# A branch hint ahead of the jump over the further feed-forward steps

## The chip, the cores and the metric

The kernel runs on one core of a Trainium2 chip. The metric is the device time of one execution in microseconds; before the change its median over 3 runs was 369.95 us.

## The reference

Four layers with residuals on x (1024 rows of 128 features) and a context of 6404 rows:

```python
x = x + softmax_attention(layernorm(x), ctx)
x = x + ffn0(layernorm(x))                  # below
x = x + linear_attention(layernorm(x), ctx) # 16 heads, layernorms of q, k, v and the output
x = x + experts(layernorm(x))               # 16 experts, top 4, one shared
```

The second layer repeats a masked feed-forward step up to three times and stops when its choice of features brings too little that is new:

```python
def step(carry):
    xc, active, history, done = carry
    h = relu((xc @ Wm.T) * active)                 # 1536 features, 512 active
    x_new = h @ Wp.T
    ck = relu(mean(x_new) @ Wc1.T) @ Wc2.T
    new_mask = top_512(softmax(ck))
    combined = clip(history + new_mask, 0, 1)
    novelty = sum(combined - history) / 512
    # if done: keep everything; otherwise take x_new, new_mask, combined
    done = done or novelty < 0.7
```

## The kernel before

Each engine has its own instruction stream, and semaphores order them. Features lie on the partitions, the 1024 rows along the free axis in two halves of 512. After the softmax attention the first feed-forward step runs, and the layer normalisation that follows it is begun at once, as if no further step came. Meanwhile VectorE and TensorE count how many of the chosen features are new; VectorE writes the outcome into `go_on` and raises `verdict`. TensorE, ScalarE and VectorE each wait for `verdict`, load `go_on` into a register and jump over the code of steps two and three where it is not positive, which is so with these inputs. Behind the jump TensorE multiplies the normalised y by `w_q` for the linear attention, half by half, and ScalarE and VectorE normalise the product.

Of the kernel before, what the change touches and what calls it, by code (L numbers as in the profile page):

```python
# [22 lines left out]
ALU = mybir.AluOpType  # L23
ACT = mybir.ActivationFunctionType
AX_X = mybir.AxisListType.X
AX_XY = mybir.AxisListType.XY

P = 128
# [3 lines left out]
NH = L // HALF  # L32
# [15 lines left out]
FULL = 1536  # L48
# [25 lines left out]
def build(nc, t):  # L74
    ctx = ExitStack()
    with ctx:
# [253 lines left out]
        def half(j):  # L330
            return slice(j * HALF, (j + 1) * HALF)
# [198 lines left out]
        def _(act):  # L530
# [6 lines left out]
            def chain_on(signal):  # L537
                count = [0]

                def link(ins):  # L540

                    count[0] += 1
                    ins.then_inc(signal, 1)
                    act.wait_ge(signal, count[0])
                return link
# [9 lines left out]
            def layer_norm(k, mid, var, eps, bias=None, sems=ln_main, link=link, gap=1):  # L555
                ln_sq, ln_r = ln_scratch(k)
                mid_s, sqd_s, var_s, rst_s, _, start_s = sems
                nth = NH * k if sems is ln_main else 0
                def squares(j):
                    act.wait_ge(mid_s, nth + j + 1)  # L560
                    if bias is None:
                        a.activation(ln_sq[:, half(j)], ps[:, mid + gap * j, :], ACT.Square).then_inc(sqd_s, 1)
                    else:
                        a.activation(ln_sq[:, half(j)], ps[:, mid + gap * j, :], ACT.Square, bias=bias[:]).then_inc(sqd_s, 1)

                def root(j):
                    act.wait_ge(var_s, nth + j + 1)
                    r = ln_r[:, half(j)]
                    link(a.activation(r, ps[:, var + gap * j, :], ACT.Ln, bias=eps[:]))
                    a.activation(r, r, ACT.Exp, scale=-0.5).then_inc(start_s, 1)  # L570

                def root_square(j):
                    act.wait_ge(start_s, nth + j + 1)
                    a.activation(ln_sq[:, half(j)], ln_r[:, half(j)], ACT.Square).then_inc(rst_s, 1)


                together = (squares, 0), (squares, 1), (root, 0), (root_square, 0), (root, 1), (root_square, 1)
                apart = (squares, 0), (root, 0), (squares, 1), (root_square, 0), (root, 1), (root_square, 1)
                for action, j in apart if k in (1, 3, 5) else together:
                    action(j)  # L580
# [118 lines left out]
            def ffn_step(k, tiles, base):  # L699
                for j in range(NH):  # L700
                    for f in range(tiles):
                        act.wait_ge(h_ready, base + j * tiles + f + 1)
                        n = (j * tiles + f) % 4
                        a.activation(h_t[:, (j * FT0 + f) if k == 0 else f, :], ps[:, FFN_BANKS[n], :], ACT.Relu,
                                     scale=active[:, f:f + 1] if k else 1.0).then_inc(h_done, 1)
                    act.wait_ge(xn_ready, NH * k + j + 1)
                    a.activation(xn[:, half(j)], ps[:, 6 + j, :], ACT.Identity, accum_out=pool_sum[:, j:j + 1])\
                     .then_inc(xn_done, 1)

            def copy_logits(k):  # L710
                for b in range(FULL // HALF):
                    act.wait_ge(ck_ready, FULL // HALF * k + b + 1)
                    a.activation(ck_row[:, b * HALF:(b + 1) * HALF], ps[:, b, :], ACT.Copy).then_inc(ck_copied, 1)

            ffn_step(0, FT0, 0)
            copy_logits(0)
            layer_norm(2, 4, 0, eps5)
            act.wait_ge(verdict, 1)
            with act.If(act.value_load(go_on[0:1, 0:1]) > 0):
                act.wait_ge(active_set, 1)  # L720
                ffn_step(1, FT, NH * FT0)
                copy_logits(1)
                act.wait_ge(verdict, 2)
                with act.If(act.value_load(go_on[0:1, 0:1]) > 0):
                    ffn_step(2, FT, NH * (FT0 + FT))
                layer_norm(2, 4, 0, eps5, sems=again, link=chain_on(actc_on))


            layer_norm(3, 4, 6, eps6)
# [36 lines left out]
        def _(dve):  # L766
# [117 lines left out]
            def logits(k, link):  # L884

                if k == 0:
                    add_ahead(0)
                dve.wait_ge(xn_done, NH * (k + 1))
                link(v.tensor_tensor(pooled[:], pool_sum[:, 0:1], pool_sum[:, 1:2], ALU.add))
                v.tensor_scalar(pooled[:], pooled[:], 1.0 / L, None, ALU.mult).then_inc(pool_ready, 1)  # L890
                if k == 0:
                    add_ahead(1)
                dve.wait_ge(r1_ready, k + 1)
                v.tensor_scalar(r1_b[:], ps[0:CK, 6, 0:1].to_broadcast([CK, P]), 0.0, None, ALU.max).then_inc(r1_set, 1)

                for b in range(FULL // HALF):
                    dve.wait_ge(ck_copied, FULL // HALF * k + b + 1)
                    link(v.tensor_reduce(bank_max[:, b:b + 1], ck_row[:, b * HALF:(b + 1) * HALF], AX_X, ALU.max))
                link(v.tensor_reduce(ck_max[:], bank_max[:], AX_X, ALU.max))
                dve.wait_ge(col_ready, k + 1)  # L900
                link(v.tensor_scalar(ck_col[:], ps[:, 6, 0:FT], ck_max[:], UNDERFLOW, ALU.subtract, ALU.max))
# [40 lines left out]

            dve.wait_ge(consts, 7)
            logits(0, link)
            below_max(link, 0, TOPK)
            tied_in_tile(link)
            for f in range(FT):
# [5 lines left out]
            v.tensor_scalar(go_on[:], fresh[:], NOVEL * TOPK, None, ALU.is_ge).then_inc(verdict, 1)  # L953
            layer_norm(2, 4, 0, eps5, y, halves=(1,))
            dve.wait_ge(verdict, 1)
            with dve.If(dve.value_load(go_on[0:1, 0:1]) > 0):
                link_on = chain_on(dvc_on)
                below_max(link_on, TOPK, FULL)
                ranks(link_on)
                v.tensor_scalar(active[:], rank[:, 0, :], TOPK - 0.5, None, ALU.is_lt).then_inc(active_set, 1)  # L960
                dve.wait_ge(active_set, 1)
                link_on(v.tensor_tensor(history[:], history[:], active[:], ALU.max))
                logits(1, link_on)
                below_max(link_on, 0, FULL)
                ranks(link_on)
                v.tensor_scalar(active[:], rank[:, 0, :], TOPK - 0.5, None, ALU.is_lt).then_inc(active_set, 1)
                dve.wait_ge(active_set, 2)
                link_on(v.tensor_tensor(joined[:], history[:], active[:], ALU.max))
                link_on(v.tensor_tensor(joined[:], joined[:], history[:], ALU.subtract))
                v.tensor_reduce(fresh[:], joined[:], AX_X, ALU.add).then_inc(fresh_set, 1)  # L970
                dve.wait_ge(fresh_sum, 1)
                v.tensor_scalar(go_on[:], ps[:, 7, 0:1], NOVEL * TOPK / P, None, ALU.is_ge).then_inc(verdict, 1)
                dve.wait_ge(verdict, 2)
                with dve.If(dve.value_load(go_on[0:1, 0:1]) > 0):
                    dve.wait_ge(xn_done, NH * 3)
                    v.memset(rank[:], 0.0)
                layer_norm(2, 4, 0, eps5, y, sems=again, link=link_on)
            for j in range(NH):
                v.tensor_tensor(x[:, half(j)], x[:, half(j)], xn[:, half(j)], ALU.add).then_inc(x_next, 1)

# [88 lines left out]
        def _(pe):  # L1069
# [212 lines left out]
                ins.then_inc(col_ready, 1)  # L1282

            ffn_step(0, y, FT0, 0)
            choose(0)
            for j in range(NH):
                pe.wait_ge(x_ahead, j + 1)
# [9 lines left out]
            add_kv(7)  # L1297
            keep_busy(2, 6)
            pe.wait_ge(verdict, 1)
            with pe.If(pe.value_load(go_on[0:1, 0:1]) > 0):  # L1300
                pe.wait_ge(ln_out, 3 * NH)
                ffn_step(1, xn, FT, NH * FT0)
                choose(1)
                pe.wait_ge(fresh_set, 1)
                one(ps[:, 7, 0:1], mean_w[:], fresh[:], fresh_sum)
                pe.wait_ge(verdict, 2)
                with pe.If(pe.value_load(go_on[0:1, 0:1]) > 0):
                    ffn_step(2, xn, FT, NH * (FT0 + FT))
                    pe.wait_ge(xn_done, NH * 3)
                for j in range(NH):  # L1310
                    mm(ps[:, 4 + j, :], center[:], x[:, half(j)], start=True, stop=False)
                    mm(ps[:, 4 + j, :], center[:], xn[:, half(j)], start=False, stop=True).then_inc(again[0], 1)
                for j in range(NH):
                    variance(2, j, j, again)
                pe.wait_ge(again[4], NH)


            for j in range(NH):
# [135 lines left out]
```

## Time and profile before

| what | value |
| --- | --- |
| median of 3 runs | 369.95 us (369.24 to 372.18) |
| profiled execution, time | 369.7 us |
| profiled execution, span | 367.9 us |
| mean granted TensorE clock | 0.981 |
| PE busy | 349.8 us (95%) |
| DVE busy | 271.9 us (74%) |
| ACT busy | 238.1 us (65%) |
| POOL busy | 121.0 us (33%) |
| chain that ended last | PE 78%, ACT 10%, DVE 8%, issue 3% |
| instruction fetches, q8 and q14 | 8 and 10 packets, 0.13 and 0.08 MB |

The span is that of the recorded instructions, and a little shorter than the time of the same execution. PE is TensorE, DVE is VectorE, ACT is ScalarE, POOL is GpSimd. "Issue" is time in which an engine waited for nothing that the profile shows.

### The profile page before, as it was taken

How to read it: one execution, taken by the hardware profiler on the slowest of the kernel's cores; microseconds unless marked ns; L12 is line 12 of the kernel's file. 1: busy time of each engine (PE TensorE's matmuls, PEld its weight loads, DVE VectorE, ACT ScalarE, POOL GpSimd, SP SyncE). 2: the span in 40 equal slices, each digit the busy share in tenths (PEclk: the TensorE clock that was granted, in tenths of full speed). 3: DMA queues.
4: the chain of work that ended last, by engine and by line, in shares of the span. 5: the costliest groups of instructions: out<-in, count | busy, mean ns of one | idle time of the engine just before them, and what ended most of it. 6: DMA issues, size and time to landing. Idle time of an engine off the chain costs nothing.

```text
span 367.9 us, 5395 instructions
## 1 busy us (share of the span) xinstructions
PE 349.8 (95%) x1497; PEld 255.2 (69%) x1497; DVE 271.9 (74%) x457; ACT 238.1 (65%) x575; POOL 121.0 (33%) x112
## 2 busy tenths in 40 slices
PE   8999999999999999999999999999959799899996
PEld 5878777757888888888888886545646385577663
DVE  3899999968988988988888889812773834784223
ACT  3998898988787787877877874543314345653120
POOL 5523131307526526569627440000000000004861
PEclk9999999999999999999999999999787999999999
DMA  4121122660321313322312000000000100008911
GB/s 131 36 74 37 36 71 59 221 215 3 107 71 36 107 63 108 107 70 101 107 40 67 14 0 3 0 1 2 0 4 1 64 2 0 0 7 195 234 31 57
DMA packets 10602, 22.82 MB, mean 62 GB/s; under 512 B 2084, under 2 KB 3240, under 8 KB 10584
## 3 DMA queue, kind: packets, MB, share of 16 engines
q1 hardware_dynamic: 10144, 22.44, 20.0%
q10 hardware_dynamic: 440, 0.16, 0.2%
q8 instruction: 8, 0.13, 0.1%
q14 instruction: 10, 0.08, 0.1%
HBM read 15.32 MB, written 0.59 MB: 43 GB/s over the span
## 4 chain that ended last, share of the span: by engine, by line
PE 78%; ACT 10%; DVE 8%; issue 3%; POOL 1%; ACTq 0%; DVEq 0%; POOLq 0%
PE ps L1073 12%; PE ps L1199 7%; PE ps L1200 6%; PE ps L1194 6%; PE ps L1192 6%; PE ps L1193 6%; PE ps L1201 6%; PE ps L1393 4%; PE ps L1127 4%; PE ps L1116 4%; ACT junk L623 3%; PE ps L1230 2%; PE ps L1257 2%; PE ps L1374 2%; PE ps L1372 2%
## 5 line engine op out<-in xcount | busy, mean ns | idle before, releaser
L849 DVE TENSOR_TENSOR e_lo<-ps,e_hi 128x512 fp32r<-128x512 f32 (+1 forms) x102 | 69.9, 685 | 17.2 <-ACT ps L677 17.2
L676 ACT ACTIVATE e_hi<-ps 128x512 fp32r<-128x512 f32 (+1 forms) x102 | 60.7, 595 | 28.8 <-PE ps L1194 28.3
L852 DVE TENSOR_TENSOR e_sum<-ps,e_sum 128x512 f32<-128x512 f32 (+1 forms) x102 | 69.4, 680 | 0.0
L828 DVE TENSOR_REDUCE pmax<-ps 128x1 f32<-128x640 f32 (+1 forms) x80 | 61.8, 821 | 2.1 <-PE ps L1127 1.6
L677 ACT ACTIVATE ps<-ps 128x512 f32<-128x512 f32 (+1 forms) x102 | 60.9, 597 | 0.0
L526 POOL TENSOR_TENSOR e<-z 128x512 f32<-128x512 f32 x15 | 19.0, 1291 | 125.5 <-DMA z<-share_rows 120.6
L1127 PE MATMUL ps<-c_hi,y_hi 128*128 (+2 forms) x160 | 48.9, 386 | 3.8 <-ACT c_hi L596 2.3
L1194 PE MATMUL ps<-y_hi,w_lo 128*128 128x512 f32 x102 | 40.7, 399 | 0.0
L1192 PE MATMUL ps<-y_hi,w_hi 128*128 128x512 f32 x102 | 40.4, 396 | 0.0
L1193 PE MATMUL ps<-y_lo,w_hi 128*128 128x512 f32 x102 | 40.2, 395 | 0.0
L1199 PE MATMUL ps<-e_hi,cn_hi 128*128 128x512 f32 x100 | 39.7, 397 | 0.3 <-DVE e_lo L849 0.2
L1200 PE MATMUL ps<-e_lo,cn_hi 128*128 128x512 f32 x100 | 39.7, 397 | 0.0
L1201 PE MATMUL ps<-e_hi,cn_lo 128*128 128x512 f32 x100 | 38.8, 388 | 0.0
L1127 PEld LDWEIGHTS ps<-c_hi,y_hi 128*128 128x128 f32 x160 | 27.4, 188 | 15.4 <-DVE pmax L828 5.6
L497 POOL TENSOR_TENSOR cn_lo<-c_in,cn_hi 128x640 fp32r<-128x640 f32 x10 | 15.7, 1574 | 62.4 <-ACT cn_hi L683 62.4
L623 ACT ACTIVATE junk<-z 128x128 f32 (+1 forms) x102 | 30.2, 300 | 2.0
L1116 PE MATMUL ps<-w_kv,c_in 128*128 128x256 f32 x102 | 30.8, 383 | 0.0
L466 POOL TENSOR_TENSOR c_lo<-e,c_hi 128x640 f32 (+1 forms) x11 | 16.0, 1452 | 40.5 <-ACT e L601 40.5
L1057 DVE TENSOR_TENSOR z<-ps,c_in 128x512 f32<-128x512 f32 x16 | 11.0, 691 | 21.5 <-PE ps L1374 17.3
L758 ACT ACTIVATE c_in<-ps 128x512 f32<-128x512 f32 x18 | 10.6, 595 | 21.8 <-PE ps L1374 21.8
L1192 PEld LDWEIGHTS ps<-y_hi,w_hi 128*128 128x128 f32 x102 | 19.2, 188 | 5.1 <-issue 0.5
L1199 PEld LDWEIGHTS ps<-e_hi,cn_hi 128*128 128x128 f32 x100 | 18.7, 187 | 5.6 <-DVE e_lo L849 1.2
(232 smaller groups left out, 652.7 us busy)
## 6 DMA issues: line engine op xcount, KB each, us to landing
z<-share_rows SPq DMA_DIRECT2D x16, 256.0 KB, 7.4
c_in<-in_ctxT SPq DMA_DIRECT2D x10, 320.0 KB, 2.8
w_hi<-c_hi SPq DMA_DIRECT2D x10, 320.0 KB, 2.5
w_lo<-c_lo SPq DMA_DIRECT2D x10, 320.0 KB, 3.0
c_in<-in_ctx SPq DMA_DIRECT2D x10, 320.0 KB, 3.4
wm<-in_wmT SPq DMA_DIRECT2D x1, 768.0 KB, 4.5
wp<-in_wpT SPq DMA_DIRECT2D x1, 768.0 KB, 5.9
e<-in_e_win SPq DMA_DIRECT2D x1, 576.0 KB, 3.8
```

What stands on the lines that cost most here:

```text
L676: a.activation(e_hi[rows, buf, half(j)], bank, ACT.Exp)
L677: a.activation(bank, bank, ACT.Exp).then_inc(e_ready, 1)
L828: v.tensor_reduce(pmax[:, group, m:m + 1], ps[:, bank:bank + 2, 0:width], AX_XY, ALU.max)\
L849: v.tensor_tensor(e_lo[rows, buf, half(j)], bank, e_hi[rows, buf, half(j)].bitcast(F32), ALU.subtract).then_inc(p_ready, 1)
L852: v.tensor_tensor(e_sum[rows, half(j)], bank, e_sum[rows, half(j)], ALU.add)\
L1127: ins = mm(ps[:, bank + b, 0:width], w, c_hi[:, bass.ds(col, width)], start=True, stop=True)
L1192: mm(out, hi, y_hi[:, half(j)], start=True, stop=False)
L1193: mm(out, hi, y_lo[:, half(j)], start=False, stop=False)
L1194: mm(out, lo, y_hi[:, half(j)], start=False, stop=True).then_inc(s_ready, 1)
L1199: mm(out, hi, e_hi[rows, buf, half(j)], start=False, stop=False)
L1200: mm(out, hi, e_lo[rows, buf, half(j)], start=False, stop=False)
L1201: mm(out, lo, e_hi[rows, buf, half(j)], start=False, stop=stop).then_inc(p_free, 1)
```

## The change

On each of the three engines a place is marked ahead of the jump: on TensorE and ScalarE right behind the first feed-forward step, on VectorE behind `logits(0, link)`. The `If` is written out as a conditional branch to a block behind the further steps (`..._onward`), with a hint that names the marked place; in the program a hint instruction then stands at that place. The code of the further steps is the same, and ends with a jump to `..._onward`.

```diff
             ffn_step(0, FT0, 0)
+            act_fork_ahead = act.mark_branch_hint_location()
             copy_logits(0)
             layer_norm(2, 4, 0, eps5)
             act.wait_ge(verdict, 1)
+            fork = nc.cur_bb
+            act.br_cond(act.value_load(go_on[0:1, 0:1]) <= 0, "act_onward", "act_further").branch_hint(act_fork_ahead)
+            nc.switch_bb("act_further", parent=fork)
...
+            act.br("act_onward")
+
+            nc.switch_bb("act_onward", parent=fork)
...
             dve.wait_ge(consts, 7)
             logits(0, link)
+            dve_fork_ahead = dve.mark_branch_hint_location()
             below_max(link, 0, TOPK)
...
             dve.wait_ge(verdict, 1)
+            fork = nc.cur_bb
+            dve.br_cond(dve.value_load(go_on[0:1, 0:1]) <= 0, "dve_onward", "dve_further").branch_hint(dve_fork_ahead)
+            nc.switch_bb("dve_further", parent=fork)
...
             ffn_step(0, y, FT0, 0)
+            pe_fork_ahead = pe.mark_branch_hint_location()
             choose(0)
...
             keep_busy(2, 6)
             pe.wait_ge(verdict, 1)
+            fork = nc.cur_bb
+            pe.br_cond(pe.value_load(go_on[0:1, 0:1]) <= 0, "pe_onward", "pe_further").branch_hint(pe_fork_ahead)
+            nc.switch_bb("pe_further", parent=fork)
+            pe.wait_ge(ln_out, 3 * NH)
+            ffn_step(1, xn, FT, NH * FT0)
...
-            with pe.If(pe.value_load(go_on[0:1, 0:1]) > 0):
-                pe.wait_ge(ln_out, 3 * NH)
-                ffn_step(1, xn, FT, NH * FT0)
...
+            pe.br("pe_onward")
+
+            nc.switch_bb("pe_onward", parent=fork)
```

## Rows read from the trace of the kernel before

**Rows 1.** Timeline around the jump: start us, us, engine, work, idle before and releaser.

```profile
270.41 0.15 DVE L953 TENSOR_SCALAR go_on<-fresh 128x1 int32<-128x1 f32 x1
...
271.98 0.69 DVE L800 SCALAR_TENSOR_TENSOR y<-z,y 128x512 f32<-128x512 f32 x1
273.15 1.29 DVE L979 TENSOR_TENSOR x<-x,e_sum 128x512 f32<-128x512 f32 x2 [0.48 <-issue]
...
275.02 2.08 PE L1073 MATMUL ps<-y,w_q 128*128 128x512 f32 x2 [3.88 <-issue]
...
280.24 1.02 PE L1073 MATMUL ps<-y,w_q 128*128 128x512 f32 x2
...
280.44 0.69 ACT L569 ACTIVATE e<-ps,eps 128x512 f32<-128x512 f32 x1 [2.71 <-PE ps L1073]
```

**Rows 2.** TensorE in one stretch: busy us (instructions), granted clock, DMA share, GB/s.

```profile
276.00:278.00 2.00, 2.00 (x8) 0.50 0.00 0
```

**Rows 3.** Instruction fetches from 270 to 278 us: packets, MB, share of 16 engines.

```profile
q8 instruction: 2, 0.03, 1.7%
```

More of the change, by code:

```diff
@@ L718, in _ @@
             act.wait_ge(verdict, 1)
-            with act.If(act.value_load(go_on[0:1, 0:1]) > 0):
[L720 to L726, printed above, removed]
+            fork = nc.cur_bb
+            act.br_cond(act.value_load(go_on[0:1, 0:1]) <= 0, "act_onward", "act_further").branch_hint(act_fork_ahead)
+            nc.switch_bb("act_further", parent=fork)
+            act.wait_ge(active_set, 1)
+            ffn_step(1, FT, NH * FT0)
+            copy_logits(1)
+            act.wait_ge(verdict, 2)
+            with act.If(act.value_load(go_on[0:1, 0:1]) > 0):
+                ffn_step(2, FT, NH * (FT0 + FT))
+            layer_norm(2, 4, 0, eps5, sems=again, link=chain_on(actc_on))
+            act.br("act_onward")
+            nc.switch_bb("act_onward", parent=fork)
             layer_norm(3, 4, 6, eps6)
@@ L955, in _ @@
             dve.wait_ge(verdict, 1)
-            with dve.If(dve.value_load(go_on[0:1, 0:1]) > 0):
[L957 to L977, printed above, removed]
@@ new lines, in _ @@
+            fork = nc.cur_bb
+            dve.br_cond(dve.value_load(go_on[0:1, 0:1]) <= 0, "dve_onward", "dve_further").branch_hint(dve_fork_ahead)
+            nc.switch_bb("dve_further", parent=fork)
+            link_on = chain_on(dvc_on)
+            below_max(link_on, TOPK, FULL)
+            ranks(link_on)
+            v.tensor_scalar(active[:], rank[:, 0, :], TOPK - 0.5, None, ALU.is_lt).then_inc(active_set, 1)
+            dve.wait_ge(active_set, 1)
+            link_on(v.tensor_tensor(history[:], history[:], active[:], ALU.max))
@@ new lines, in _ @@
+            logits(1, link_on)
+            below_max(link_on, 0, FULL)
+            ranks(link_on)
+            v.tensor_scalar(active[:], rank[:, 0, :], TOPK - 0.5, None, ALU.is_lt).then_inc(active_set, 1)
+            dve.wait_ge(active_set, 2)
+            link_on(v.tensor_tensor(joined[:], history[:], active[:], ALU.max))
+            link_on(v.tensor_tensor(joined[:], joined[:], history[:], ALU.subtract))
+            v.tensor_reduce(fresh[:], joined[:], AX_X, ALU.add).then_inc(fresh_set, 1)
@@ L978, in _ @@
+            dve.wait_ge(fresh_sum, 1)
+            v.tensor_scalar(go_on[:], ps[:, 7, 0:1], NOVEL * TOPK / P, None, ALU.is_ge).then_inc(verdict, 1)
+            dve.wait_ge(verdict, 2)
+            with dve.If(dve.value_load(go_on[0:1, 0:1]) > 0):
+                dve.wait_ge(xn_done, NH * 3)
+                v.memset(rank[:], 0.0)
+            layer_norm(2, 4, 0, eps5, y, sems=again, link=link_on)
+            dve.br("dve_onward")
+            nc.switch_bb("dve_onward", parent=fork)
             for j in range(NH):
@@ L1299, in _ @@
             pe.wait_ge(verdict, 1)
-            with pe.If(pe.value_load(go_on[0:1, 0:1]) > 0):
-                pe.wait_ge(ln_out, 3 * NH)
-                ffn_step(1, xn, FT, NH * FT0)
[L1303 to L1306, printed above, removed]
-                with pe.If(pe.value_load(go_on[0:1, 0:1]) > 0):
[L1308 to L1315, printed above, removed]
+            fork = nc.cur_bb
[3 more added lines that the diff above has]
+            ffn_step(1, xn, FT, NH * FT0)
+            choose(1)
+            pe.wait_ge(fresh_set, 1)
+            one(ps[:, 7, 0:1], mean_w[:], fresh[:], fresh_sum)
+            pe.wait_ge(verdict, 2)
+            with pe.If(pe.value_load(go_on[0:1, 0:1]) > 0):
+                ffn_step(2, xn, FT, NH * (FT0 + FT))
+                pe.wait_ge(xn_done, NH * 3)
+            for j in range(NH):
+                mm(ps[:, 4 + j, :], center[:], x[:, half(j)], start=True, stop=False)
+                mm(ps[:, 4 + j, :], center[:], xn[:, half(j)], start=False, stop=True).then_inc(again[0], 1)
+            for j in range(NH):
+                variance(2, j, j, again)
+            pe.wait_ge(again[4], NH)
+            pe.br("pe_onward")
+            nc.switch_bb("pe_onward", parent=fork)
             for j in range(NH):
```

## The prediction

> Where the change acts, the end is set by TensorE's way past the skipped steps. The verdict that all three engines wait for is written at about 270.56 us. TensorE has run out of filler matmuls at 271.14 us (275.02 minus 3.88) and stands idle for 3.88 us with nothing but "issue" named, though its next operand, the first half of y, is ready [rows 1]. In the same stretch two instruction blocks of about 16 KB come in on queue q8 [rows 3], which I read as the jump target and the block behind it. VectorE passes the same kind of jump within 1.17 us (271.98 to 273.15), so its code seems to be on hand.
>
> [...]
## The result, and the profile after

| what | before | after |
| --- | --- | --- |
| median of 6 runs | 369.60 us (367.41 to 372.18) | 364.79 us (364.02 to 367.07) |
| span of the profiled execution | 367.9 us | 363.1 us |
| mean granted TensorE clock in it | 0.981 | 0.995 |

The ratio of the times is 0.9898, with a 95% interval of 0.986 to 0.9936. The medians are 4.8 us apart; the ratio stands for 3.8 us.

The page of the changed kernel, busy time and instruction fetches. Queue q8 has one packet less than before, q14 one more:

```profile
PE 346.9 (96%) x1497; PEld 252.2 (69%) x1497; DVE 271.9 (75%) x457; ACT 238.0 (66%) x575; POOL 121.1 (33%) x112
...
q8 instruction: 7, 0.11, 0.1%
q14 instruction: 11, 0.09, 0.1%
```

The timeline of the changed kernel around the jump; its lines answer to those of [rows 1] (L1085 stands for L1073, L806 for L800, L991 for L979, L960 for L953):

```profile
267.27 1.65 PE L1085 MATMUL ps<-cn_hi,ones_r 128*128 128x512 f32 x6
...
268.38 0.15 DVE L960 TENSOR_SCALAR go_on<-fresh 128x1 int32<-128x1 f32 x1
...
269.54 1.12 PE L1085 MATMUL ps<-y,w_q 128*128 128x512 f32 x2 [0.63 <-issue]
269.95 0.69 DVE L806 SCALAR_TENSOR_TENSOR y<-z,y 128x512 f32<-128x512 f32 x1
...
270.71 0.60 ACT L562 ACTIVATE e<-ps 128x512 f32<-128x512 f32 x1 [5.83 <-PE ps L1085]
...
272.52 0.69 ACT L569 ACTIVATE e<-ps,eps 128x512 f32<-128x512 f32 x1 [1.22 <-PE ps L1085]
...
273.24 0.63 ACT L570 ACTIVATE e<-e 128x512 f32<-128x512 f32 x1
273.50 1.29 DVE L991 TENSOR_TENSOR x<-x,e_sum 128x512 f32<-128x512 f32 x2 [2.85 <-issue]
...
274.77 0.68 DVE L799 TENSOR_TENSOR y<-ps,e 128x512 f32<-128x512 f32 x1
```

TensorE's idle time in front of the first product with `w_q` fell from 3.88 to 0.63 us, and two passes of that product take 1.12 and no longer 2.08 us. From that product to ScalarE's first logarithm (L569) it is 2.98 us where it was 5.42. The traces also record the branch instruction itself, which the lines above leave out: TensorE's is recorded as 3.81 us long before and 0.37 us after. VectorE goes the other way: its idle time in front of the residual additions rose from 0.48 to 2.85 us, and its multiply L799 stands behind them, though the root that it needs (L570) was done at 273.87. VectorE's branch is recorded as 0.09 us long, and its wait lies behind it. The hints stand in the trace as well, as `BRANCH_PREFETCH_HINT`, one an engine and 0.05 to 0.06 us long: TensorE's (L1297) at 250.0 us, 19.1 us ahead of its branch, ScalarE's (L716) at 251.2 us, 17.9 us ahead, and VectorE's (L951) at 258.4 us, 12.1 us ahead. The trace of the kernel before has none. The next place where TensorE waits for VectorE shows what of this reached it, before and after:

```profile
286.93 1.10 PE L1073 MATMUL ps<-e_sum,kv_b 128*128 128x512 f32 x2 [0.21 <-DVE k_den L994]
...
279.51 1.10 PE L1085 MATMUL ps<-e_sum,kv_b 128*128 128x512 f32 x2 [0.70 <-DVE k_den L1006]
```

The clock held, as TensorE's windows of the changed kernel show (busy us and instructions, granted clock, DMA share, GB/s); [rows 2] had 0.50:

```profile
270.00:272.00 2.00, 2.00 (x12) 1.00 0.05 12
272.00:274.00 2.00, 2.00 (x12) 1.00 0.00 0
```

Instruction fetches of the changed kernel, first from 252 to 256 us, then from 267 to 274 us:

```profile
q8 instruction: 1, 0.02, 1.9%
...
q8 instruction: 1, 0.02, 0.9%
q14 instruction: 1, 0.01, 0.5%
```

Only one q8 packet is left at the jump, where [rows 3] had two. It moves at 270.3 us, 1.1 us behind the branch and 0.7 us behind the product, when TensorE already works in the code behind the jump. Before, the two moved 1.4 us behind the branch and 0.6 us behind the product. The packet at 254.1 us has its counterpart in the kernel before, at 255.0 us and at nearly the same place in TensorE's stream; but this time the jump, 15 us later, needs nothing more. What goes with TensorE's hint shows across the eight traces, those of the experiments below among them. Times are from TensorE's branch; the product's start is that of the kernels that have no wait put in ahead of it:

| traces | TensorE's hint | q8 packets in the 20 us ahead of the branch | branch recorded as | q8 packets in the 5 us behind the branch | product starts | q8 packets of the whole kernel |
| --- | --- | --- | --- | --- | --- | --- |
| three without TensorE's hint | none | 1, at 14.7 to 16.9 us ahead | 3.81 to 3.91 us | 2, at 1.4 to 1.5 and 4.5 to 4.6 us | 3.86 to 3.96 us behind | 8 |
| five with it | 19.0 to 21.1 us ahead | 1, at 14.9 to 17.0 us ahead | 0.37 us | 1, at 1.1 to 1.7 us | 0.42 us behind (three traces) | 7 |

With the hint the code behind the jump was on hand 0.42 us after the branch and ahead of any packet behind it, so it had come in before the branch, and the only q8 packet in the 45 us ahead of the branch is the one that moves between hint and branch, 4.1 us behind the hint in the changed kernel. By the times that packet brought the code behind the jump, which its counterpart in the kernels without the hint did not. That is read from the times: no record names the code that a packet carries or the engine that it is for.

How the lead of the changed kernel grows and shrinks, as the difference of equal instructions' start in the two traces: 2.03 us when the verdict is loaded, 5.48 us at the first product with `w_q`, 7.92 us at ScalarE's first logarithm, 7.42 us when TensorE waits for VectorE's `k_den`, 4.82 us at the end. The 2.03 us ahead of the jump are put down to other things than the change: 0.5 us of them were there at 7 us already, and in the profiled execution of before TensorE's clock was at half from 256.3 to 263.1 us, which it was not in that of after. Nor are the last 2.6 us the jump's, as far as the traces tell: in the execution of after the clock was at half from 296.3 to 299.7 us, and the lead fell there from 7.2 to 5.8 us; at VectorE's last addition it was still 5.5 us, and 0.7 us went in the landing of the output. What lies at the jump is 3.45 us up to the first product, 2.44 us up to the logarithm, and 0.50 us given back.

### The profile page after: what moved, and what is told of

Read it like the earlier page. It is cut to its first block, busy times and chain, and to the rows that moved or that the text cites. A ratio compares the mean times of both kernels' runs of the same rounds, so it can differ in the third digit from the quotient of the medians.

```text
span 363.1 us, 5398 instructions
## 1 busy us (share of the span) xinstructions
PE 346.9 (96%) x1497; PEld 252.2 (69%) x1497; DVE 271.9 (75%) x457; ACT 238.0 (66%) x575; POOL 121.1 (33%) x112
## 4 chain that ended last, share of the span: by engine, by line
PE 78%; ACT 9%; DVE 8%; issue 3%; ACTq 0%; DVEq 0%; POOL 0%; POOLq 0%
PE ps L1085 12%; PE ps L1211 7%; PE ps L1212 7%; PE ps L1206 6%; PE ps L1204 6%; PE ps L1205 6%; PE ps L1213 6%; PE ps L1411 4%; PE ps L1139 4%; PE ps L1128 4%; ACT junk L623 3%; PE ps L1269 2%; PE ps L1390 2%; PE ps L1392 2%; PE ps L1391 2%
## 5 line engine op out<-in xcount | busy, mean ns | idle before, releaser
L1204 PEld LDWEIGHTS ps<-y_hi,w_hi 128*128 128x128 f32 x102 | 19.1, 188 | 5.1 <-issue 0.5
```

Of the source, the lines that this page charges most:

```text
L1204: mm(out, hi, y_hi[:, half(j)], start=True, stop=False)
```

## The experiments

Each of them is the changed kernel with hints taken out, and in two of them with a wait put in. The first four ran beside 25 runs of the kernel before (median 369.64 us), the last two beside 13 (median 371.32 us). The idle time is TensorE's, in front of the first product with `w_q`; the stretch is from there to ScalarE's first logarithm; "VectorE" is the time from its branch to its next instruction. The times between instructions are those of one profiled execution of each kernel.

| kernel | median us | ratio to before (interval) | idle us | stretch us | VectorE us |
| --- | --- | --- | --- | --- | --- |
| before | 369.60 | | 3.88 | 5.42 | 0.58 |
| after, three hints | 364.79 | 0.9898 (0.986 to 0.9936) | 0.63 | 2.98 | 2.96 |
| no hint | 368.99 | 0.9982 (0.9939 to 1.0024) | 4.17 | 5.55 | 0.58 |
| TensorE's alone | 365.62 | 0.9854 (0.9764 to 0.9944) | 0.24 | 2.98 | 0.58 |
| ScalarE's and VectorE's | 371.23 | 1.0038 (0.9993 to 1.0082) | 2.72 | 4.56 | 2.90 |
| TensorE's, held back | 368.19 | 0.9991 (0.9937 to 1.0045) | 2.12 | 2.98 | 0.58 |
| TensorE's, held back longer | 369.89 | 0.9988 (0.9946 to 1.0029) | 3.58 | 5.56 | 0.58 |
| TensorE's and ScalarE's | 362.91 | 0.9798 (0.9725 to 0.9871) | 0.23 | 2.98 | 0.58 |

### No hint, the jump written out

```diff
-            pe_fork_ahead = pe.mark_branch_hint_location()
...
-            pe.br_cond(pe.value_load(go_on[0:1, 0:1]) <= 0, "pe_onward", "pe_further").branch_hint(pe_fork_ahead)
+            pe.br_cond(pe.value_load(go_on[0:1, 0:1]) <= 0, "pe_onward", "pe_further")
```

and the same for ScalarE and VectorE.

> The jump written out as in the changed kernel, but with no hint on any engine. If the hints bring the gain: as the kernel before, 369.6 us within 0.4%; TensorE idle about 3.9 us ahead of the first product with w_q, two 16 KB fetches on q8 at the jump, granted clock 0.50 for some microseconds behind it. If the new order of the code blocks brings it: about 364.8 us and an idle of about 0.6 us. VectorE's way over the jump (0.3 us from branch to next instruction before, 3.0 us after the change) tells whether its loss came with the layout (it is there again) or with its hint (it is gone).

Measured: 368.99 us, level with before. Its fetches from 267 to 275 us, and its timeline:

```profile
q8 instruction: 2, 0.03, 1.4%
q14 instruction: 1, 0.01, 0.2%
```

```profile
272.70 2.07 PE L1083 MATMUL ps<-y,w_q 128*128 128x512 f32 x2 [4.17 <-issue]
...
278.25 0.69 ACT L569 ACTIVATE e<-ps,eps 128x512 f32<-128x512 f32 x1 [2.84 <-PE ps L1083]
```

The two q8 packets, the idle time and the passes at half speed are back, and TensorE's branch is recorded as 3.91 us long. The way in which the jump is written brings nothing; and VectorE passes in 0.58 us, which is also what it took before the change (the 0.3 us above are too short), so its loss after the change doesn't come with the layout of the blocks either.

### TensorE's hint alone

The lines above taken out for ScalarE and VectorE, and left in for TensorE.

> The hint on TensorE alone. If TensorE's fetch sets the end: as the changed kernel or up to 0.5 us faster, 364.2 to 364.8 us, idle of TensorE about 0.6 us, the clock not halved behind the jump, VectorE over its jump in 0.3 us so that its multiply by the root starts about 0.5 us sooner than after the change. If ScalarE's hint is needed too, ScalarE's first square comes some 2.5 us late and the time is near 367 us. If VectorE's late passage comes from the layout and not from its hint, its 3 us stay.

Measured: 365.62 us (four runs: 361.56, 365.61, 365.63 and 365.77), with the changed kernel's time inside its interval. That is 0.8 us above the times expected; three of the four executions had a mean granted clock of 0.986, and the fourth 1.000. The timeline:

```profile
271.93 1.12 PE L1083 MATMUL ps<-y,w_q 128*128 128x512 f32 x2 [0.24 <-issue]
...
273.09 0.60 ACT L562 ACTIVATE e<-ps 128x512 f32<-128x512 f32 x1 [4.16 <-PE ps L1083]
```

TensorE's branch is recorded as 0.37 us long. ScalarE, without a hint, starts 1.16 us behind TensorE's product, as it does after the change (1.17 us): its hint isn't needed. The hint on TensorE alone holds the gain.

### The hints of ScalarE and VectorE alone

The lines taken out for TensorE.

> The hints on ScalarE and VectorE alone. If TensorE's fetch sets the end: as the kernel before, 369.6 us within 0.4%, TensorE idle 3.9 us and its clock at half behind it; VectorE's late passage (3.0 us), if its hint causes it, is hidden behind TensorE's. If the other two engines' hints brought part of the gain: between 365 and 368.5 us.

Measured: 371.23 us, no gain, and a little above what was expected. TensorE is held at its jump as before (3.96 us from branch to next product, 3.86 us before; the branch is recorded as 3.90 us long, and two q8 packets move); its idle time is shorter only because its fillers ended later. And VectorE's late passage is there:

```profile
275.38 1.13 PE L1085 MATMUL ps<-y,w_q 128*128 128x512 f32 x2 [2.72 <-issue]
275.75 1.29 DVE L991 TENSOR_TENSOR x<-x,e_sum 128x512 f32<-128x512 f32 x2 [2.81 <-issue]
```

The clock was at half from 276.4 to 279.8 us only, half as long as in the kernel before.

### TensorE's hint, and TensorE held back

```diff
             nc.switch_bb("pe_onward", parent=fork)
+            pe.wait_ge(x_next, 2 * NH)
```

> The hint on TensorE alone, but TensorE waits behind the jump until VectorE has written both halves of x (the end of its residual additions), so that it idles for about 3.3 us with its code at hand. If the idle time is what lowers the clock: granted clock 0.50 for some microseconds behind it, the stretch from the first product with w_q to ScalarE's first logarithm about 5.4 us and not 3.0, and a time of about 368.5 to 369.5 us. If the fetch, and not the idle time, went with the low clock: the clock stays at 1.0, the stretch takes 3.0 us, and the time is about 367 us.

Measured: 368.19 us. TensorE starts the product 3.35 us after its branch, 3.86 us before and 0.42 us after the change. But its fillers ended later than counted on, so that the idle time was 2.12 us and not 3.3, and the clock did not fall in the profiled execution:

```profile
274.62 1.12 PE L1083 MATMUL ps<-y,w_q 128*128 128x512 f32 x2 [2.12 <-DVE x L989]
```

```profile
274.00:276.00 2.00, 1.38 (x6) 1.00 0.00 0
276.00:278.00 2.00, 2.00 (x10) 1.00 0.00 0
```

Holding TensorE back gives nearly all of the gain away. How much of that is the later start alone doesn't follow: six of the ten executions took 367.4 to 368.4 us and four took 371.8 to 372.5 us with a mean clock of 0.971, and only one of the six has a trace. On the clock the run leaves both theories open, and the next one tries a longer wait.

### TensorE held back longer

As above, with one more operation of VectorE, on a tile that nobody reads any more, ahead of its residual additions:

```diff
             nc.switch_bb("dve_onward", parent=fork)
+            link(v.tensor_scalar(tie_out, tie_out, 1.0, None, ALU.mult))
```

> As the run with TensorE's hint alone and a wait for VectorE's residual additions behind the jump (TensorE idle about 3.2 us there, clock not halved in the profiled execution, 368.2 us), with one more 128x512 operation of VectorE ahead of those additions: TensorE idles 3.9 to 4.1 us, as long as in the kernel before, with its code at hand. If an idle time of that length halves the clock: granted clock 0.50 behind it, 5.0 to 5.5 us from the first product with w_q to ScalarE's first logarithm, and 369.5 to 371 us. If the block fetch itself goes with the low clock: 3.0 us in that stretch and 368.8 us. Either way it shows what the idle time costs when nothing is fetched.

Measured: 369.89 us, which is 0.9988 of before. The idle time was 3.58 us, a little under what was aimed at, and the releaser is a finished operation of VectorE, not a fetch. Timeline, then TensorE's windows:

```profile
275.41 2.07 PE L1084 MATMUL ps<-y,w_q 128*128 128x512 f32 x2 [3.58 <-DVE x L990]
...
280.97 0.69 ACT L569 ACTIVATE e<-ps,eps 128x512 f32<-128x512 f32 x1 [2.84 <-PE ps L1084]
```

```profile
276.00:278.00 2.00, 2.00 (x6) 0.50 0.00 0
278.00:280.00 2.00, 2.00 (x8) 0.50 0.00 0
```

With the code at hand and the idle time put back by a wait, clock, stretch (5.56 us) and time are those of before. TensorE's branch is recorded as 0.37 us long, so it did not wait for code. In this profiled execution the half-speed stretch came with the idle time alone, and the theory that it needs the wait for the fetch has fallen.

### Without VectorE's hint

The lines taken out for VectorE alone.

> The changed kernel without VectorE's hint. If that hint is what sends VectorE for a block at its jump: VectorE is over the jump in 0.6 us (2.9 us with the hint), its first multiply by the root does not wait for the residual additions, and the time is the changed kernel's or up to 0.5 us less, 364.2 to 364.8 us. If ScalarE's hint does it (both were on in the runs that showed it): VectorE's 2.9 us stay. If both are harmless, the time is that of TensorE's hint alone within the spread.

Measured: 362.91 us, 0.9798 of before, four runs.

```profile
268.91 1.12 PE L1084 MATMUL ps<-y,w_q 128*128 128x512 f32 x2 [0.23 <-issue]
...
270.45 1.29 DVE L990 TENSOR_TENSOR x<-x,e_sum 128x512 f32<-128x512 f32 x2 [0.48 <-issue]
...
273.27 0.69 DVE L799 TENSOR_TENSOR y<-ps,e 128x512 f32<-128x512 f32 x1 [1.46 <-ACT e L570]
```

VectorE passes in 0.58 us again, and its multiply starts 1.38 us after ScalarE's logarithm and waits for ScalarE alone; after the change it started 2.25 us after it. So VectorE's passage is slow only with its own hint; that hint was not tried without ScalarE's. From the first product with `w_q` to TensorE's wait for `k_den` it is 9.46 us here and 9.96 us in the changed kernel. The time is lower than the 364.2 us expected at the least; the interval touches that of the changed kernel, and two of the four executions had a mean granted clock of 1.000, which none of the changed kernel had (0.981 to 0.995). Only some 0.5 us of the difference are shown by the traces to be VectorE's.

## Why the prediction was right

Forecast were 364.8 us, between 363.2 and 369.8; measured were 364.79 us (369.60 us before). **The main cause is that TensorE no longer waits for its code behind the jump.** With the hint its idle time there was 0.63 us instead of 3.88 us; with no hint on any engine the same code took 368.99 us and the idle time was 4.17 us, and with TensorE's hint alone the kernel took 365.62 us. TensorE's branch instruction is itself recorded as 3.8 to 3.9 us long in the three kernels without its hint, and as 0.37 us in the five with it. By the traces the earlier start is worth 3.45 us and the full clock behind it 2.44 us.

*A block fetch holds TensorE at the jump, and the hint moves it ahead.* Right. Before, a 16 KB packet on queue q8 moved 1.4 us behind TensorE's branch, the next product started 3.86 us behind that branch, and a second packet moved 0.6 us behind the product. After, the product starts 0.42 us behind the branch and only one packet moves, 0.7 us behind the product. The hint is recorded 19.1 us ahead of the branch, where the prediction took twenty, and one q8 packet moves in between, at 254.1 us. The packets on q8 had 16 KB (0.13 MB in 8), those on q14 8 KB (0.09 MB in 11). That the two packets at the jump of the kernel before carried the jump target and the code behind it was the author's reading; the traces show their times and their size.

*TensorE's first product behind the jump starts 1.2 us after the verdict is written, which brings 3.2 us.* Right, if a little low: it started 1.0 us after it (269.54 less 268.53), and the gain up to the product was 3.45 us.

*The clock stays up, which brings at most 2.7 us.* Right, with 2.44 us: the stretch from TensorE's first product with `w_q` to ScalarE's first logarithm fell from 5.42 to 2.98 us. The cause was the idle time, as supposed: with TensorE's hint kept and TensorE made to idle for 3.58 us by a wait for VectorE, the granted clock was 0.50 again, the stretch took 5.56 us and the kernel 369.89 us, 0.9988 of before. With a shorter wait, and 2.12 us of idle time, the clock held. Each of these is one profiled execution.

*The sum is at most 5.9 us, of which 5.2 us were taken.* The two terms came to 5.89 us. The forecast was lowered because an idle time would stay and the clock might dip; the idle time stayed at 0.63 us and did not bring the clock down. What made the total smaller was something else, in the next point and in the spread of the clock elsewhere: at TensorE's next wait for VectorE the two terms less the 0.50 us given back make 5.39 us. That the median came out within 0.01 us is chance. Forecast were 5.2 us off a median of 369.95 us; measured were 4.8 us off one of 369.60, and 3.8 us by the ratio, whose interval of 0.6 to 1.4% leaves open whether the kernel is faster by over 1%, as was held likely. Single executions of the changed kernel lay between 364.02 and 367.07 us, and the profiled ones differed by +2.0 us ahead of the jump and -2.6 us far behind it, mostly where the clock fell in one of them and not in the other.

*VectorE has its code at hand, and the other engines' hints help or do no harm.* This step failed. That VectorE passes its jump without a wait is right for the kernel before (0.58 us from branch to next instruction); but not with its hint. After the change it is 2.96 us. A packet moves on q14 1.0 us behind the branch, but one does so in the kernel before too, at 1.2 us; what is new is that a second one follows 0.9 us behind VectorE's next instruction, where it was 11.2 us, and that is how the two q8 packets lay about TensorE's product before the change, the second 0.6 us behind it. In the run without VectorE's hint it is 0.58 us; with ScalarE's and VectorE's hints alone it is 2.90 us. The step "VectorE needs to be free only after that" held for the kernel before and not for the changed one: the residual additions ended at 274.8 us, 0.9 us after the root that the next multiply needed, and of that 0.5 us reached TensorE's next wait. ScalarE's hint was thought to be needed and was not: without it ScalarE started 1.16 us behind TensorE's product, with it 1.17 us.

*The other side, a hint that displaces code still to be run, 373.8 us.* Didn't come about on TensorE: in the changed kernel it was busy for 17.95 of the 18.00 us from 250 to 268 us, between its hint and its branch.

A comparison at equal mean clock does not settle how the gain divides. Of the executions whose mean granted clock was 0.991, four of the kernel before took 367.8 us on average, three with no hint 367.8 us, three of the changed kernel 364.4 us, which is 3.4 us. But at 0.981 nine of the kernel before took 369.3 us on average and one of the changed kernel 367.1 us, and at 0.986 there is one of each, 367.1 and 366.9 us: at the same mean clock the difference was 3.4, 2.2 and 0.2 us. Over all executions the mean clock was 0.979 before (25), 0.982 with no hint (10) and 0.989 after (6).

Open stays how VectorE's hint comes to slow its passage. It stands 31 recorded instructions ahead of the branch, TensorE's 87 and ScalarE's 14, and VectorE did not wait without it. A hint placed earlier on VectorE was not tried, nor VectorE's hint without ScalarE's. ScalarE's hint changes the fetches too: the q14 packet that moves between 245 and 249 us, present in the five kernels without that hint, is missing in the three with it.

## What to carry to other kernels

Where an engine starts late behind a jump and the profile names only "issue", see how long the trace records its branch (here 3.8 to 3.9 us on TensorE with the wait, 0.37 us without; VectorE's wait lay behind a branch of 0.09 us), and whether two instruction packets move, one behind the branch and one 0.6 to 0.9 us behind the engine's next instruction. One packet alone says nothing: 1.1 to 1.7 us behind a branch it moved here without any wait for code as well. Such an engine is the one to try a branch hint on, placed early: here TensorE's stood 19 us ahead of the branch, and no other place was tried. Put it on the engine whose passage is long and sets the end, and measure each hint by itself: on an engine that passes in 0.6 us there is little to win, and here VectorE's hint cost it 2.4 us, of which 0.5 us reached TensorE. Price an idle stretch of TensorE together with the half-speed work behind it: here 3.45 us of lateness cost 5.9 us.

## What the runs showed of the hardware that wasn't expected

- A hint can slow an engine that passed its jump without a wait: VectorE's passage went from 0.58 to 2.96 us with its hint, and back to 0.58 us without it.
- The packet is only the middle of the wait: before the change TensorE branched at 271.15 us, the first q8 packet moved from 272.5 to 273.4 us, and its next product came at 275.0 us.
- The granted clock behind TensorE's idle time at the jump, one profiled execution each: idle for 0.23, 0.24, 0.63 and 2.12 us, it stayed at full speed; for 2.72 us, half speed for 3.4 us; for 3.58, 3.88 and 4.17 us, half speed for 6.8 us.
- The granted clock differs from one execution of the same kernel to the next: over 38 runs of the kernel before its mean lay between 0.971 and 0.991, and the times between 367.1 and 372.6 us (four runs at 0.991 took 367.3 to 368.2 us, eight at 0.971 took 370.9 to 372.6 us).
- Idle time isn't all that lowers the clock: in the kernel before it fell to half at 256.3 us, with TensorE busy for 5.95 of the 6 us ahead. Its windows there:

```profile
252.00:254.00 2.00, 1.95 (x16) 1.00 0.00 0
254.00:256.00 2.00, 2.00 (x6) 1.00 0.03 8
256.00:258.00 2.00, 2.00 (x8) 0.56 0.00 0
```
